# A graph layer on one core: the last three steps of G behind the first multiplication and the first fold, and the stride moved from ScalarE's copies to TensorE's reads

## The edit

The first 13 steps of G stay in the loop ahead; steps 13, 14 and 15 follow the first multiplication and the first fold on TensorE. Steps 12 to 15 of G write to work bank 4, acc bank 1, work bank 5 and work bank 3 instead of the two acc banks in turn. Multiplication 0 waits for the copies of G steps 0 to 10 only, and each later one of the first group for the copies that it reads. On ScalarE the tanh of chunk 0 becomes one instruction at step 17, and the copies of G steps 13 to 15 follow the tanh of chunk 1. ScalarE's copies of the turned x become contiguous, and TensorE reads them with a stride of 128 elements as the moving operand of the product with `W_proj`. The semaphore of the three weight loads is split, so that the first product with `W_proj` no longer waits for `W_gcn`.

```diff
-FIRST_TANH = 15
+FIRST_TANH = 17
+G_EARLY = 13
...
+        late_banks = (work[:, 4, :], acc[:, 1, :], work[:, 5, :], work[:, 3, :])
+        def g_bank(m):
+            return acc[:, m % 2, :] if m < X_STEPS - 4 else late_banks[m - X_STEPS + 4]
...
-            for dst, src in ((wp_sb[:, :], w_proj), (bp_sb[:, :], b_proj.rearrange("(d a) -> d a", a=1)),
-                             (wg_sb[:, :], w_gcn)):
-                act.dma_start(dst, src).then_inc(weights_loaded, 16)
+            act.dma_start(wp_sb[:, :], w_proj).then_inc(proj_loaded, 16)
+            act.dma_start(bp_sb[:, :], b_proj.rearrange("(d a) -> d a", a=1)).then_inc(proj_loaded, 16)
+            act.dma_start(wg_sb[:, :], w_gcn).then_inc(gcn_loaded, 16)
...
+            def copy_g(m):
+                act.wait_ge(g_ready, m + 1)
+                S.activation(g_flat[:, m * GROUP:(m + 1) * GROUP], g_bank(m), ACT.Copy).then_inc(g_copied, 1)
-            for s in range(X_STEPS + G_BEHIND):
+            for s in range(G_EARLY + G_BEHIND):
...
-                    S.activation(x_t[s % 4][:, :].rearrange("d (p t) -> d t p", t=TILES),
-                                 work[:, s % 3, :].rearrange("d (t p) -> d t p", t=TILES), ACT.Copy).then_inc(xt_copied, 1)
+                    S.activation(x_t[s % 4][:, :], work[:, s % 3, :], ACT.Copy).then_inc(xt_copied, 1)
...
-                m = s - G_BEHIND
-                if m >= 0:
-                    act.wait_ge(g_ready, m + 1)
-                    S.activation(g_flat[:, m * GROUP:(m + 1) * GROUP], acc[:, m % 2, :], ACT.Copy).then_inc(g_copied, 1)
-                part = s - FIRST_TANH
-                if 0 <= part < TILES:
-                    act.wait_ge(turned, 1)
-                    t = t_tiles[:, 0, part * CHUNK:(part + 1) * CHUNK]
-                    ins = S.activation(t, t, ACT.Tanh)
-                    if part == TILES - 1:
-                        ins.then_inc(filtered, 1)
-            for k in range(1, HEAD - 1):
-                filter(k)
+                if s >= G_BEHIND:
+                    copy_g(s - G_BEHIND)
+                if s == FIRST_TANH:
+                    filter(0)
+            filter(1)
+            for m in range(G_EARLY, X_STEPS):
+                copy_g(m)
...
+            def make_g(m):
+                w, n = divmod(m, 4)
+                pe.wait_ge(h2_ready, 4 * w + 4)
+                if m == 0:
+                    pe.wait_ge(gcn_loaded, 16)
+                if 2 <= m < X_STEPS - 4:
+                    pe.wait_ge(g_copied, m - 1)
+                elif m == X_STEPS - 3:
+                    pe.wait_ge(g_copied, m - 1)
+                for b in range(TILES):
+                    rows = h2_t[:, w % 2, n * TILES + b, :, :].rearrange("p q r -> p (q r)")
+                    ins = T.matmul(g_bank(m)[:, b * D:(b + 1) * D], rows, wg_sb[:, :], start=True, stop=True)
+                ins.then_inc(g_ready, 1)
-            for s in range(X_STEPS + G_BEHIND):
+            for s in range(G_EARLY + G_BEHIND):
...
-                    T.matmul(work[:, 3 + m % 3, :], wp_sb[:, :], x_t[m % 4][:, :], start=True, stop=True)\
+                    T.matmul(work[:, 3 + m % 3, :], wp_sb[:, :], x_t[m % 4][:, :].rearrange("d (t p) -> d p t", t=TILES),
+                             start=True, stop=True)\
                         .then_inc(pre_ready, 1)
...
-            pe.wait_ge(g_copied, X_STEPS)
+                if s >= G_BEHIND:
+                    make_g(s - G_BEHIND)
...
                 pe.wait_ge(filtered, k + 1)
+                if k == 0:
+                    pe.wait_ge(g_copied, X_STEPS - 5)
+                elif k < CHUNKS:
+                    pe.wait_ge(g_copied, max(X_STEPS - 5, 2 * c + 2))
...
+            multiply(0)
+            pe.wait_ge(fold_ready, 1)
+            fold_slot(0)
+            for m in range(G_EARLY, X_STEPS):
+                make_g(m)
             for k in range(ALL):
                 g, c = divmod(k, CHUNKS)
-                if k == 1:
-                    multiply(0)
-                    pe.wait_ge(fold_ready, 1)
-                if k % 2 == 1 and k < LAST:
+                if k % 2 == 1 and 1 < k < LAST:
                     fold_slot(k // 2)
```

More of the change, by code:

```diff
@@ L99, in build @@
         work = ctx.enter_context(nc.psum_tensor("work", [D, 6, GROUP], F32))
+        late_banks = (work[:, 4, :], acc[:, 1, :], work[:, 5, :], work[:, 3, :])
+        def g_bank(m):
+            return acc[:, m % 2, :] if m < X_STEPS - 4 else late_banks[m - X_STEPS + 4]
         warm_set = sem("warm_set")
         eye_loaded = sem("eye_loaded")
-        weights_loaded = sem("weights_loaded")
+        proj_loaded = sem("proj_loaded")
+        gcn_loaded = sem("gcn_loaded")
         consts_loaded = sem("consts_loaded")
@@ L433, in _ @@
                     if m == 0:
-                        act.wait_ge(weights_loaded, 48)
+                        act.wait_ge(proj_loaded, 32)
                     act.wait_ge(pre_ready, m + 1)
@@ L508, in _ @@
                     if m == 0:
-                        pe.wait_ge(weights_loaded, 48)
+                        pe.wait_ge(proj_loaded, 32)
                     pe.wait_ge(xt_copied, m + 1)
```

## The computation

```python
def gnn(h, adj, simlar, W_proj, b_proj, W_gcn, b_gcn):   # called with simlar = adj
    sim = jnp.tanh(adj * simlar)
    filt = sim * (adj > 0)
    vals, idx = jax.lax.top_k(filt, 350)                 # per row
    new_adj = ...                                        # the kept values at their places
    h2 = jnp.tanh(h @ W_proj + b_proj)
    return jax.nn.relu(new_adj @ (h2 @ W_gcn) + b_gcn)

x = layernorm(x + gnn(x, adj, adj, ...), axis=-1)
```

## Where the time went without the edit

| quantity | value |
|---|---|
| median of 3 runs | 1029.28 us (1027.27 to 1030.33) |
| the profiled execution | 1029.57 us, its span 1027.8 us |
| PE busy | 1005.0 us (98%) |
| DVE / ACT / POOL busy | 931.2 / 931.6 / 803.5 us |
| DMA moved | 282.57 MB, mean 275 GB/s |
| share of the chain that ended last, PE | 90% |
| product of x with W_proj (L513) in that chain | 0.86 us a step, 16 steps |
| scatter of x into SBUF (L428) on ACT | about 1.1 us a step |
| copy of G into SBUF (L443) on ACT | about 0.61 us a step |
| granted PE clock, 40 to 50 us | 0.65 and 0.67 |

### One profiled run, no edit

How to read it: one execution, slowest core, us unless ns; L and a number is a source line. 1 busy time by engine, 2 the same in 40 slices (tenths; PEclk the granted TensorE clock), 3 DMA queues, 4 the chain that set the end, 5 groups by cost and what they waited for, 6 DMA issues and landing times.

```text
span 1027.8 us, 9124 instructions
## 1 busy us (share of the span) xinstructions
PE 1005.0 (98%) x3311; PEld 444.0 (43%) x3311; DVE 931.2 (91%) x459; ACT 931.6 (91%) x484; POOL 803.5 (78%) x1075
## 2 busy tenths in 40 slices
PE   8899899999999999999999999999999999999995
PEld 5644344444444444444444444444444444444432
DVE  0879999999999989999998999999899999989992
ACT  7797998989899998989989898998989899899993
POOL 6477988889888878878887897888798788878301
PEclk9899999999999999999999999999999999999998
DMA  9968998989798888979888897988889798888601
GB/s 317 347 217 295 319 312 273 302 270 329 249 312 293 284 283 283 320 246 313 292 285 285 273 322 248 317 291 282 290 271 319 250 321 281 282 296 288 208 1 32
DMA packets 167711, 282.57 MB, mean 275 GB/s; under 512 B 83056, under 2 KB 100080, under 8 KB 167664
## 3 DMA queue, kind: packets, MB, share of 16 engines
q0 software_dynamic: 147456, 269.03, 78.5%
q1 hardware_dynamic: 19632, 12.73, 4.1%
q10 hardware_dynamic: 576, 0.20, 0.1%
HBM read 277.17 MB, written 4.19 MB: 274 GB/s over the span
## 4 chain that ended last, share of the span: by engine, by line
PE 90%; DVE 5%; issue 2%; DMA 1%; ACT 1%; SPq 0%; POOL 0%; POOLq 0%; ACTq 0%
PE acc L546 80%; PE work L535 6%; DVE t_tiles L332 2%; DVE a_tiles L323 2%; PE acc L523 2%; PE work L513 1%; DMA g_sb<-in_x 1%; PE acc L554 1%; PE work L504 1%; ACT t_tiles L414 0%; DVE a_tiles L325 0%; DVE stats L302 0%; SPq L251 0%; ACT g_sb L443 0%; DVE y_sb L297 0%
## 5 line engine op out<-in xcount | busy, mean ns | idle before, releaser
L546 PE MATMUL acc<-t_tiles,g_sb 128*128 128x512 f32 x2048 | 897.1, 596 | 2.3 <-ACT t_tiles L414 1.5
L638 POOL DMA_DIRECT2D a_tiles<-in_adj x1024 | 745.1, 736 | 164.9 <-PE work L535 105.0
L546 PEld LDWEIGHTS acc<-t_tiles,g_sb 128*128 128x128 f32 x2048 | 384.2, 190 | 491.4 <-issue 485.0
L332 DVE STREAM_TRANSPOSE t_tiles<-a_tiles 128x4096 f32<-128x4096 f32 x128 | 568.1, 4438 | 29.2 <-ACT a_tiles L392 28.1
L414 ACT ACTIVATE t_tiles<-t_tiles 128x4096 f32<-128x4096 f32 x127 | 458.6, 3611 | 61.4 <-DVE t_tiles L332 60.9
L392 ACT ACTIVATE a_tiles<-a_tiles 128x4096 f32<-128x4096 f32 x104 | 375.4, 3610 | 2.9 <-DVE a_tiles L325 2.9
L325 DVE TENSOR_SCALAR a_tiles<-a_tiles 128x4096 f32<-128x4096 f32 x104 | 234.8, 2258 | 6.4 <-DMA a_tiles<-in_adj 6.4
L323 DVE SCALAR_TENSOR_TENSOR a_tiles<-a_tiles 128x4096 f32<-128x4096 f32 x24 | 105.3, 4386 | 28.0 <-DMA a_tiles<-in_adj 28.0
L535 PE MATMUL work<-a_tiles,fold_bf 128*32 128x512 bf16 x960 | 65.9, 393 | 3.1 <-issue 3.1
L616 POOL TENSOR_TENSOR o_sb<-y_sb,mean 128x512 f32<-128x512 f32 x15 | 26.5, 1765 | 39.1 <-DVE var_eps L317 38.8
L535 PEld LDWEIGHTS work<-a_tiles,fold_bf 128*32 128x32 bf16 x960 | 19.9, 94 | 54.9 <-issue 40.6
(11 more groups left out here) (49 smaller groups left out, 125.4 us busy)
## 6 DMA issues: line engine op xcount, KB each, us to landing
a_tiles<-in_adj POOLq DMA_DIRECT2D x1024, 256.0 KB, 4.8
x_sb<-in_x SPq DMA_DIRECT2D x16, 256.0 KB, 2.7
out_dram<-o_sb SPq DMA_DIRECT2D x16, 256.0 KB, 3.3
g_sb<-in_x SPq DMA_DIRECT2D x3, 1024.0 KB, 10.5
g_sb<-in_x SPq DMA_DIRECT2D x4, 256.0 KB, 3.9
eye_sb<-in_eye ACTq DMA_DIRECT2D x1, 64.0 KB, 3.3
wp_sb<-in_L_gnn_W_proj ACTq DMA_DIRECT2D x1, 64.0 KB, 3.7
wg_sb<-in_L_gnn_W_gcn ACTq DMA_DIRECT2D x1, 64.0 KB, 6.2
```

What stands on the lines that cost most here:

```text
L332: V.transpose(t_tiles[:, k % T_RING, :].rearrange("p (b i r) -> p i b r", i=STRIPS, r=32), a_chunk(k).rearrange("p i (b r) -> p i b r", r= ...
L546: ins = T.matmul(acc[:, g % 2, :], g_sb[:, c, b, :], t_tiles[:, k % T_RING, b * GROUP:(b + 1) * GROUP], start=(c == 0 and b == 0), stop=(c ...
L638: pool.dma_start(a_tiles[32 * q + j:32 * q + 32:4, n % A_RING, :, :], strips[j::4, :, at:at + RUN]).then_inc(a_loaded[n % A_RING], 16)
```

## Timing with the edit

The edit cost 0.60% of the run time.

The changed kernel takes 1034.58 us (median of 6 runs, 1034.33 to 1036.52) against 1028.72 us for the kernel before (6 runs, 1027.27 to 1030.33). The ratio is 1.0060, with a 95% interval of 1.0047 to 1.0072: slower by about 6 us. The profiled execution took 1034.72 us, its span 1032.9 us. The two spans differ by 5.1 us, a little less than the medians, as the profiled execution of the kernel before (1029.57 us) lay 0.85 us above its median.

A forecast was written before the change was run, and what follows sets the result against it. PE, busy 98% of the span from the first multiplication on, sets the end. Gains of 2 to 4.5 and 2 to 4 us, less one or two for ScalarE, were summed to 5 to 7.5, taken as 6: 1023.3 us, range 1019.0 to 1028.8.

The forecast's parts named there:

- the way to the other side: PE's product with W_proj: strided read doubles its 0.86 us, 14 steps add 12 us, end near 1031.5; slower 0.10.
- The earlier start: On PE, multiplication 0 starts near 42.5 us, multiplication 1 at 53.5 to 55.5 instead of 57.8: 2 to 4.5 gained.
- The allowance of 2 us for a lower clock: At multiplication 0 on PE: after idling some 2.5 us, about 2 us of lower clock.
- The second gain: Fold about 5 us earlier frees the first buffer; most of PE's 3.12 us hole at 102.90 closes: 2 to 4 us.
- less one or two: ScalarE, nearly full until 100 us, may hold back a microsecond or two of the gains.

## Looking back

### Why the prediction was wrong

The forecast was 1023.3 us, in a range of 1019.0 to 1028.8, with 0.70 on faster. The time was 1034.58, against 1028.72 for the kernel before.

**The step that failed: the product with W_proj was left at 0.86 us in the sum, without a reason, and its doubling stood only as the way to the other side, with slower at 0.10.** That way ended near 1031.5 us, which the range left out. With TensorE's strided read the product takes 1.74 us a step. That is the main cause of the measured outcome. With ScalarE writing the stride again and everything else of the change kept, the kernel takes 1024.04 us, 10.5 us less than the whole change; with the stride alone moved to TensorE in the old kernel it takes 1035.66 us against 1029.12.

Where it bites is plain in the trace before: PE was the chain from 10.94 us to 38.26 us, with 14 of the 16 products in it, and ScalarE followed it. To take 0.5 us a step off ScalarE and add 0.88 us a step to PE was a bad trade there. G step 10 began 12.4 us later (49.85 against 37.42 us, with the stride on either side of otherwise the same kernel), which is 14 products of 0.88 us each. Some 10.7 us of it reach the end of the span, as multiplication 0 took 7.13 us in the whole change and 8.80 with the stride on ScalarE.

**The way to the other side was right in kind and 3 us short in time.** It put multiplication 1 near 62.7 us and the end near 1031.5; they came at 65.81 and 1034.58. The 62.7 fits a start of multiplication 0 as soon as TensorE is through with its steps of G, although the forecast itself put the tanh of chunk 0 behind ScalarE's copy of G step 10; 12 us on its own 53.5 would have been 65.5. ScalarE's program puts the tanh of chunk 0 behind the copy of G step 10, so it moved out with G in the changed kernel: the copy began at 50.78, the tanh ended at 54.90, and PE idled 2.41 us although that chunk had been turned since 38.84 us. The late copies of G then held back ScalarE's square of the fourth chunk, and VectorE with it, for 9.40 us.

**The earlier start was right, once the strided read is gone.** Forecast: multiplication 0 near 42.5 us, multiplication 1 at 53.5 to 55.5, a gain of 2 to 4.5 us. With the stride back on ScalarE: 42.51 and 55.05 us, a gain of 2.74. The allowance of 2 us for a lower clock was used too: multiplication 0 took 8.80 us instead of 7.13.

**The second gain was right there too.** Forecast: an earlier fold frees the first buffer, VectorE loses less, and PE's hole near 103 us, where it stands before a fold, closes for 2 to 4 us. With the stride back on ScalarE the load that waits for the first fold starts at 52.64 us instead of 58.17, VectorE's stop of 6.05 us for a load is gone, and ScalarE's square that ends the hole comes 4.0 us earlier; the hole falls from 3.12 to 1.30 us and the work behind it goes at full clock, 3.4 us together. Less 0.5 us lost in between, 0.37 of it where multiplication 3 waits for ScalarE's tanh, the two gains make the 5.6 us by which the span falls. The parts of the forecast's sum, 2 to 4.5 and 2 to 4 us less one or two, give 2 to 7.5 us and not the 5 to 7.5 that it wrote.

In the whole change the hole gives back 3.4 us as well, but not in the way that was forecast: its first fold starts later than before (62.07 against 56.85 us), and so does the next load (63.40 against 58.17). There the hole is shorter because TensorE reaches it 8.57 us later and ScalarE's square comes only 6.75 us later.

**The two edits do not simply add up.** Against 1029.12 us for the kernel before, the new order alone gained 5.1 us and the stride alone cost 6.5; beside the strided read the new order gained only about 1 us, and in the new order the stride cost 10.5. With the strided read in the old order, two of the four parts of the tanh of chunk 0 were done before G step 10 was through, and the clock stayed full, so that the stop that the new order was to take out was already 5.1 us shorter.

The Trainium skill, "Advanced Engine Details and Errata", section "Memory Cachelines", says of the 16-byte lines of SBUF that one needs "at least two hits on a cacheline to absorb SRAM access latency". The runs agree: fp32 reads 8 bytes apart, two to a line, took 613 ns a matmul, and reads 16 or 512 bytes apart, each on another line than the one before, 1070 and 1042 ns, against 594 ns for contiguous ones. By that sentence a slower read would have been the likely case here.

### What to carry to other kernels

A stride has a price on the engine that carries it, so move it to the engine with slack in that stage: here ScalarE wrote x with a stride at 1.1 us instead of 0.59 and the first multiplication started no later for it (42.51 us, against 42.93 with contiguous copies and a read 8 bytes apart), while TensorE paid 0.88 us a step on the chain. For an fp32 moving operand on TensorE, neighbours side by side or 8 bytes apart kept the rate here within some 3%, and 16 bytes apart nearly halved it. When a change joins two edits, price each at the engine that ends last in that stage, by itself and beside the other: here the new order gained 5.1 us alone and about 1 us beside the strided read, and the stride cost 6.5 us alone and 10.5 in the new order.

### What the runs showed of the hardware

The price of the stride in these four points is a step, not a slope: a matmul of 128 x 128 by 128 x 512 in fp32 took 594, 613, 1070 and 1042 ns with neighbours of the moving operand 4, 8, 16 and 512 bytes apart.

The same idle time did not always bring the same clock. PE idled 2.41 us before multiplication 0 in four kernels, in one trace each; with the stride back on ScalarE and with a read 16 bytes apart the multiplication then took 8.80 and 8.83 us, and in the whole change and with a read 8 bytes apart 7.13 us. Here are the lines from the timelines of two of them, with the stride back on ScalarE, then at 8 bytes:

```profile
42.51 8.80 PE L561 MATMUL acc<-t_tiles,g_sb 128*128 128x512 f32 x16 [2.41 <-ACT t_tiles L421]
```

```profile
42.93 7.13 PE L560 MATMUL acc<-t_tiles,g_sb 128*128 128x512 f32 x16 [2.41 <-ACT t_tiles L421]
```

The granted clock from 40 to 50 us was 0.83 in the first, a mix of the levels of 1.2 and 2.4 GHz, and 1.00 in the second, 2.4 GHz throughout. No run here tells why.
